# Last stage of an attention-and-experts kernel: first output projection ahead of the last down projection, three row sums ahead, two row sums on the Pool engine

## What was changed

`project_out(0)` moves from behind the last job's `down` to between its transposes (`turn_hidden`) and `down`. LEAD goes from 2 to 3: `sum_rows` of pairs 0, 1 and 2 stand ahead of `finish(0)` on VectorE. The sums of pairs 6 and 7 go to the Pool engine, behind its last gather issue, with a semaphore of their own; VectorE makes those of pairs 0 to 5.

```diff
+POOL_SUMS = (6, 7)
-        LEAD = 2
+        LEAD = 3
@@ gpsimd, behind the gathers of y_hi
+            for k in POOL_SUMS:
+                for t in (2 * k, 2 * k + 1):
+                    pool.wait_ge(s_lo[t], 16)
+                    pool.wait_ge(s_hi[t], 16)
+                pool.wait_ge(s_o, k - GATES + 1)
+                pool.tensor_tensor(gate[:, k % GATES, :, :], y_lo_pairs[k], xs[:, 2 * k:2 * k + 2, :],
+                                   ALU.add).then_inc(s_sum_pool, 1)
@@ scalar, gates(k)
-                act.wait_ge(s_sum, k + 1)
+                if k in POOL_SUMS:
+                    act.wait_ge(s_sum_pool, POOL_SUMS.index(k) + 1)
+                else:
+                    act.wait_ge(s_sum, k + 1)
@@ tensor, job_step
+                if nxt is None:
+                    pe.wait_ge(s_yTl, B)
+                    pe.wait_ge(s_ol, 1)
+                    pe.wait_ge(s_rest, NT // 2)
+                    project_out(0)
                 after = expert(j + 2) if turned is not None else None
                 down(j, u, this)
@@ tensor, end
-            wait(pe, s_dT, JOBS)
-            pe.wait_ge(s_yTl, B)
-            pe.wait_ge(s_ol, 1)
-            pe.wait_ge(s_rest, NT // 2)
-            for b in range(B):
+            for b in range(1, B):
@@ vector, end
             for k in range(NT // 2):
                 finish(k)
-                if k + LEAD < NT // 2:
+                if k + LEAD < POOL_SUMS[0]:
                     sum_rows(k + LEAD)
```

More of the change, by code:

```diff
@@ L266, in moe_mix_kernel @@
         s_kv = sem("s_kv"); s_mix = sem("s_mix"); s_amix = sem("s_amix"); s_qTp = sem("s_qTp")
-        s_yTh = sem("s_yTh"); s_yTl = sem("s_yTl"); s_att = sem("s_att"); s_sum = sem("s_sum")
+        s_yTh = sem("s_yTh"); s_yTl = sem("s_yTl"); s_att = sem("s_att"); s_sum = sem("s_sum"); s_sum_pool = sem("s_sum_pool")
         s_rest = sem("s_rest"); s_out = sem("s_out"); s_whole = sem("s_whole")
```

## The computation

```
xn = layernorm(x)                       # x: 8 x 256 x 256, fp32
h = layernorm(xn) * ln_w + ln_b
Q, K, V = split(h @ W_in + b_in);  Q, K = rope(Q), rope(K)
A = sum over the sequence of (K / |K|) * V
s = (A * Q) @ W_out + b_out + xn
# experts: the best 2 of 8, softmax weights w0, w1, inner size 512
y = w0 * expert(e0, xn) + w1 * expert(e1, xn)     # silu(x Wg) * (x Wu) @ Wd
out = x + s * silu(y)
```

## Baseline

| | before |
|---|---|
| time, median of 3 (all) | 297.68 us (297.68, 302.56, 296.2) |
| profiled execution, its own time / its span | 297.99 us / 296.1 us |
| mean granted TensorE clock | 0.971 of full speed; 1.00 from 270 us to 292 us |
| busy share of the span: PE, DVE, ACT, POOL | 95%, 52%, 42%, 69% |
| PE share of the chain that ended last | 87% |
| last gather issue of the Pool engine, start + length | 286.22 + 0.97 us |
| issue of such a gather to its landing, min / median / max | 2.7 / 3.2 / 4.9 us |
| end of VectorE's last addition, ahead of the last store | 293.59 us |

### Profiler output for the unedited kernel

The page is one execution under the profiler, slowest core; times in us unless marked ns, Lnnn a source line. Parts: engine busy times, 40 slices in busy tenths (PEclk is TensorE's granted clock), DMA queues, the critical chain, the costliest instruction groups (busy, mean ns, idle before and its releaser), DMA issues.

```text
span 296.1 us, 6508 instructions
## 1 busy us (share of the span) xinstructions
PE 280.3 (95%) x1712; PEld 244.8 (83%) x1713; DVE 153.5 (52%) x381; ACT 123.0 (42%) x288; POOL 204.2 (69%) x174
## 2 busy tenths in 40 slices
PE   7969985999999999999999999999999999997994
PEld 7545874888878898888989898988989898986993
DVE  2884488898864434333333334343333334343696
ACT  3582064656665343434343433434343433433221
POOL 3489923777778999909979919929916915777760
PEclk9795798899999999999999999999999999999999
DMA  6999993323653362631542742661561134544474
GB/s 197 375 352 356 396 387 129 114 111 119 253 184 101 121 221 68 205 117 54 197 125 74 243 131 69 199 198 54 197 197 55 54 126 113 157 140 133 140 225 146
DMA packets 32384, 50.60 MB, mean 171 GB/s; under 512 B 3057, under 2 KB 27377, under 8 KB 31346
## 3 DMA queue, kind: packets, MB, share of 16 engines
q1 hardware_dynamic: 26704, 30.17, 30.9%
q0 software_dynamic: 5376, 20.19, 21.2%
q10 hardware_dynamic: 290, 0.08, 0.1%
HBM read 28.22 MB, written 22.21 MB: 170 GB/s over the span
## 4 chain that ended last, share of the span: by engine, by line
PE 87%; DVE 6%; ACT 2%; issue 2%; DMA 1%; POOL 1%; ACTq 0%; SPq 0%; DVEq 0%; POOLq 0%
PE bank L879 35%; PE bank L901 18%; PE bank L812 11%; PE bank L888 6%; PE bank L838 4%; PE bank L849 3%; PE bank L841 2%; PE bank L822 2%; PE bank L775 1%; PE bank L753 1%; PE bank L731 1%; PE bank L828 1%; DMA xs<-in_x 1%; PE bank L746 1%; DVE hT L994 1%
## 5 line engine op out<-in xcount | busy, mean ns | idle before, releaser
L879 PE MATMUL bank<-gu_h,parts_j 128*128 x312 | 100.2, 402 | 0.5 <-DVE work_a L1123 0.5
L879 PEld LDWEIGHTS bank<-gu_h,parts_j 128*128 128x128 f32 x312 | 55.7, 189 | 10.6 <-issue 0.7
L879 PE MATMUL bank<-gu_l,parts_j 128*128 x156 | 61.6, 395 | 0.0
L1216 DVE TENSOR_TENSOR parts_j<-bank,parts_j 128x512 fp32r<-128x512 f32 x39 | 27.0, 692 | 65.1 <-ACT parts_j L677 65.1
L901 PE MATMUL bank<-dn_h,parts_j 128*128 x312 | 55.2, 277 | 1.7 <-DVE parts_j L1216 1.7
L901 PEld LDWEIGHTS bank<-dn_h,parts_j 128*128 128x128 f32 x312 | 49.8, 188 | 5.2 <-issue 1.9
L1210 DVE SCALAR_TENSOR_TENSOR work_j<-bank,wrow,work_j 128x512 f32<-128x512 f32 x39 | 29.3, 751 | 46.9 <-PE bank L879 46.9
L682 ACT ACTIVATE work_j<-bank 128x256 f32<-128x256 f32 x39 | 15.0, 385 | 84.1 <-PE bank L901 84.1
L463 POOL TENSOR_TENSOR gu_h<-st_gu,ones 128x2048 fp32r<-128x2048 f32 x7 | 25.2, 3601 | 29.9 <-PE bank L901 29.9
L901 PE MATMUL bank<-dn_l,parts_j 128*128 x156 | 43.2, 277 | 0.0
L437 POOL DMA_INDIRECT rows<-xn,slots_i x32 | 32.2, 1006 | 13.5 <-issue 8.5
(11 more groups left out here) (161 smaller groups left out, 447.4 us busy)
## 6 DMA issues: line engine op xcount, KB each, us to landing
st_gu<-in_w_gu POOLq DMA_DIRECT2D x6, 1024.0 KB, 5.1
rows<-parts_j SPq DMA_DIRECT2D x1, 5304.0 KB, 23.5
xg<-rows SPq DMA_DIRECT2D x39, 136.0 KB, 2.2
given<-parts_j SPq DMA_DIRECT2D x1, 4992.0 KB, 22.6
given<-work_j SPq DMA_DIRECT2D x39, 128.0 KB, 1.7
work_j<-in_w_dn POOLq DMA_DIRECT2D x6, 512.0 KB, 4.2
st_gu<-in_w_gu SPq DMA_DIRECT2D x2, 1024.0 KB, 15.4
work_a<-in_x POOLq DMA_DIRECT2D x4, 512.0 KB, 4.4
```

Of the source, the lines that this page charges most:

```text
L879: ins = pe.matmul(bank[2 * up + u][:, :], a[:, u, k, :], c, start=(n == 0), stop=(n == 3 * KD - 1))
L1216: dve.tensor_tensor(dT_l[:, u, :, :], bank[4][:, :], dT_h[:, u, :, :].bitcast(F32), ALU.subtract).then_inc(s_dT, 1)
```

## On the chip

Slower: a run takes 1.0% more time than it did.

The changed kernel took 299.09 us (median of 5, 296.23 to 303.99) against 296.20 us in the same comparison: ratio 1.0104, interval [1.0054, 1.0153]. It is slower, by about 3 us or 1%, and 299.09 us lies above the range that was forecast (up to 298.7 us). The same kernel in two later comparisons gave 1.0015 [0.9972, 1.0057] and 1.0149 [1.0097, 1.0200].

A forecast was written before the change was run, and what follows sets the result against it. Bound by TensorE's projections and, close behind, Pool's gathered rows: 290.0 + 1.3 + 0.63 + 0.69 + 0.69 plus handovers gives 293.4 us against 293.59 us, leaving about 0.2 us; forecast 297.4 us, 8 in 10 between 295.9 and 298.7 us.

The forecast's parts named there:

- First projection inside the wait: TensorE, last block: twelve matmuls, about 1.42 us, fit the 1.7 us gap before the down projection; later projections come 1.4 us earlier.
- The gathers as the second limit: Last stage: rows gathered by Pool, then sum, gate, product, addition, end at 293.4 us against 293.59 us; about 0.2 us left.
- When the last rows arrive: Pool's gathers: issues stay where they are; the last rows were estimated at 290.0 us.
- The Pool sum: Chain of the last rows: the sum takes 1.30 us on Pool, from a like operation, instead of 0.68 us on VectorE.
- The way to slower that was named: Pool and VectorE hinder each other, a Pool sum takes 2.4 us, time 298.6 us; chance of slower 0.02.
- The sum, redone from the mark: Last rows' chain: 290.0 + 1.3 + 0.63 + 0.69 + 0.69 is 293.3 us, with handovers 293.4 us.

## Afterwards

### Why the prediction was wrong

**The main cause.** The prediction took the end of VectorE's last addition as the end, with the last store behind it as before, and put the close of the Pool engine at nothing: it forecast 297.4 us, slightly faster. That step failed. The kernel, which measured 299.09 us against 296.20 us, also has a closing instruction on the Pool engine, its drain, and can't end before it; in eight traces of six different kernels of this study the drain ended 6.62 to 6.63 us after Pool's last instruction, whatever that was: a gather issue, a sum of 1.28 us or a write of 0.10 us. Before the change Pool's last instruction ended at 287.19 us and the drain at 293.8 us, hidden behind the last store (295.8 us). Giving Pool the sums of the last two pairs moved its last instruction behind the landing of the last gather, and the drain became the last thing to end: SyncE, the engine that issues the last store, waits 2.3 us for it at the close in all three traces of the changed kernel, 0.2 us in the kernel before. With these two Pool sums alone, the projection and the sums ahead as before, it waited 2.2 us, and the last addition ended where it had. One write of 0.10 us, added to the kernel before on Pool behind VectorE's last addition, made the end wait 4.6 us for the drain and took 1.0123 times the time [1.0008, 1.0238], with nothing else changed. With all sums put back on VectorE, the other two parts of the change kept, the wait was 0.2 us again and the ratio 0.9998 [0.9951, 1.0046].

All stage times below count from the mark, the start of ScalarE's last copy of hidden values (272.30 us before), ahead of which the kernels do the same work.

**First projection inside the wait.** Forecast: 1.4 us earlier on TensorE. Right: the last projection ended 1.42 us earlier, and 0.31 us of TensorE's 1.71 us wait was left.

**The gathers as the second limit.** Forecast: most of the 1.4 us is lost to them, some 0.2 us is left. The mechanism was right. With projection and third sum ahead but all sums on VectorE, VectorE waited 2.66 us for gathers where it had waited 2.28 us for the first projection and 0.60 us for a gather; its last addition ended 0.07 us earlier and the stage took 23.78 us against 23.85 us.

**When the last rows arrive.** The forecast said that the change leaves the issues of the gathers where they are, and set the last rows at 290.0 us, 17.7 us from the mark. The issues moved. The last one began at 13.9 us from the mark before, at 13.4 us in two traces of the change and at 14.4 us in the third; the last rows landed at 16.8 us in one of the first two and at 18.4 us in the third. That the estimate lies between them is luck.

How long an issue takes goes with what VectorE does when it begins. In the eight traces, from 255 us on, an issue took 0.95 to 0.96 us when it began during a VectorE operation with an input in PSUM, even with 0.6 us of that left. When it began during one with both inputs in SBUF, it took longer by what was left of that operation less some 0.13 us, up to 1.48 us in all (the one exception began within 0.02 us of the operation, which took 0.73 us instead of 0.69 us itself). With three sums ahead, the last issue began at 14.3 and 14.4 us where the first gather of a second row had been issued 5.5 us ahead of the mark (two traces), and at 13.3 to 13.4 us where it had been issued 5.7 us ahead (three traces). This is read from the traces; no run took VectorE's operations away.

**The Pool sum.** Forecast: 1.30 us from a like operation. Measured: 1.27 to 1.30 us undisturbed, and 1.59, 1.68 and 1.81 us in three that began beside a VectorE addition. Forecast for the end of the last addition: about 0.2 us earlier. Measured: 0.7 us and 0.8 us earlier in two traces of the change (20.60 and 20.52 us from the mark against 21.29 us), 0.8 us later in the other (22.11 us). The step missed by what the gathers did, told above.

**The way to slower that was named** was that Pool and VectorE hinder each other. They do, but it isn't the main cause. VectorE's addition with both inputs in SBUF took up to 1.59 us instead of 0.69 us when a Pool sum ran beside it. It ended 0.54 to 0.63 us after the Pool sum, as if it had been held for most of that sum, while its products with an input in PSUM stayed at 0.68 to 0.70 us. The Trainium skill, "SBUF — State Buffer", section "SBUF: two separate sides", says that a Pool operation that reads SBUF and a VectorE operation with two SBUF inputs take one pair of ports in turn, each for a whole instruction; these rows agree, and so do the Pool sums of 1.59 to 1.81 us that began second. In the two traces of the change where the last addition came earlier the held additions cost VectorE 0.4 to 0.5 us, in the third 1.1 us. None of it reached the end by itself: VectorE waited 0.22 us for the last Silu afterwards in all three.

**The sum, redone from the mark.** Two traces of the change: the last store landed at 22.8 and 22.7 us, where it was 23.5 us before, so the change did gain 0.7 and 0.8 us there; then 2.3 us for the drain and some 0.2 us for the close give 25.3 and 25.2 us against 23.85 us, a loss of 1.4 us, 0.5% of the time. The other trace lost 3.0 us (26.80 us): beside the drain its last gather was issued 1.0 us later than in those two (three of its issues took 1.14 to 1.39 us; the kernel before has one such of 1.28 us) and took 4.06 us to land instead of 3.44 us in one of them. The same slow issues stand in the trace with the sum of pair 6 alone on Pool, where the stage took 24.87 us though the drain was hidden: they aren't a price of the Pool sums, which stand behind all of them.

**What stays open.** The three comparisons of the same change gave 1.0104, 1.0015 and 1.0149, or 0.4 to 4.4 us. The end stage explains 1.4 us in two traces and 3.0 us in one. The mark itself moved between 268.8 and 275.4 us in eight traces, along with TensorE's granted clock in the first 60 us; this part holds no changed order of work. The mean clock goes with the ratios: in the comparison that gave 1.0015 the executions compared had 0.980 with the change and 0.977 before, in the one that gave 1.0149 they had 0.976 and 0.984 (a part of that is the longer close, which lies behind TensorE's work). Whether the change shifts the clock or the mark on average isn't settled.

### What to carry to other kernels

Before moving work onto the Pool engine at the end of a kernel, read the rows of the program's closing line: find how long after Pool's last instruction its drain ends, and put that beside the landing of the last store. A late Pool instruction, however small, is priced by how far that drain then reaches beyond the last store, and not by its own duration. And when one wait is filled, look for the next limit of the engine downstream (here VectorE, held by the gathers) before counting the gain.

### What the runs showed of the hardware

Pool's closing drain ended 6.62 to 6.63 us after its last instruction in all eight traces, after a gather issue as after a write of 128x1, and it isn't counted in the busy times. A VectorE operation with two SBUF inputs that met a Pool sum took up to 1.59 us instead of 0.69 us. A gather issue of the Pool engine that began during such an operation took up to 1.48 us instead of 0.96 us, and 0.96 us beside an operation with an input in PSUM.
